# Expert results normalized batch by batch on VectorE, inside the turns of the linear attention

**Profiler page.** How to read it: one execution, slowest core, us unless ns; L and a number is a source line. 1 busy time by engine, 2 the same in 40 slices (tenths; PEclk the granted TensorE clock), 3 DMA queues, 4 the chain that set the end, 5 groups by cost and what they waited for, 6 DMA issues and landing times. The chain is left out here.

```text
span 917.9 us, 19421 instructions
## 1 busy us (share of the span) xinstructions
PE 783.4 (85%) x5733; PEld 614.5 (67%) x5734; DVE 550.4 (60%) x1870; ACT 428.1 (47%) x1033; POOL 333.6 (36%) x506
## 2 busy tenths in 40 slices
PE   6999999766859999999605869999999989999992
PEld 4888888534748888897202436677888767888881
DVE  3676678795424444555134756888788736655555
ACT  4777787201425555565001213357777844323221
POOL 1021122304726666664775623200000153443330
PEclk9999999988979999999856879999999999999997
DMA  7000000031999999996332300111111023744401
GB/s 265 2 2 2 1 2 25 30 121 47 356 282 363 380 362 372 343 326 229 98 103 74 92 4 14 36 37 34 32 38 36 15 84 71 181 116 107 99 0 47
DMA packets 73034, 110.77 MB, mean 121 GB/s; under 512 B 17328, under 2 KB 45804, under 8 KB 72798
## 3 DMA queue, kind: packets, MB, share of 16 engines
q1 hardware_dynamic: 45194, 73.81, 26.3%
q0 software_dynamic: 9456, 19.15, 6.7%
q10 hardware_dynamic: 18288, 16.65, 5.3%
HBM read 95.51 MB, written 19.57 MB: 125 GB/s over the span
## 5 line engine op out<-in xcount | busy, mean ns | idle before, releaser
L2455 POOL DMA_INDIRECT held<-token_rows,f x127 | 127.0, 1000 | 114.5 <-issue 77.9
L2315 POOL TENSOR_SCALAR newton<-agg 128x1 f32<-128x1 f32 x32 | 7.1, 222 | 287.3 <-DVE agg L1728 287.2
L1152 PE MATMUL ps<-shared 128*128 128x512 f32 x408 | 99.1, 392 | 0.0
L1913 DVE COPY f<-ps 96x128 f32<-96x128 f32 x127 | 36.5, 287 | 93.4 <-PE ps L1214 92.7
L1152 PEld LDWEIGHTS ps<-shared 128*128 128x128 f32 x408 | 76.3, 188 | 17.5 <-issue 1.5
L1654 ACT ACTIVATE held<-ps 128x256 f32<-128x256 f32 x127 | 48.7, 383 | 71.2 <-DMA slot_rows<-held 47.0
L2466 POOL DMA_INDIRECT held<-slot_rows,sidx x64 | 62.6, 978 | 31.8 <-issue 18.8
L1205 PE MATMUL ps<-wraw,e 128*128 128x192 f32 x256 | 56.6, 346 | 16.0 <-DMA wraw<-in_C_w 12.0
L1640 ACT ACTIVATE e<-ps 128x256 f32<-128x256 f32 x127 | 48.1, 378 | 39.9 <-PE ps L1195 39.9
L2052 DVE CUSTOM_DVE_ANT_0 ps<-ps,c_smask_bf 128x256 f32<-128x256 f32 x128 | 51.9, 447 | 14.8 <-PE ps L943 14.8
L1690 ACT ACTIVATE shared<-pT 128x512 fp32r<-128x512 f32 x34 | 21.5, 633 | 73.5 <-DVE pT L2254 73.5
(11 more groups left out here) (282 smaller groups left out, 2083.3 us busy)
## 6 DMA issues: line engine op xcount, KB each, us to landing
wraw<-in_C_w SPq DMA_DIRECT2D x64, 320.0 KB
held<-in_C_w SPq DMA_DIRECT2D x63, 320.0 KB
slot_rows<-held ACTq DMA_DIRECT2D x127, 128.0 KB
kbd<-combine_F SPq DMA_DIRECT2D x15, 512.0 KB
wraw<-in_F_w SPq DMA_DIRECT2D x17, 384.0 KB
kbd<-kbd SPq DMA_DIRECT2D x96, 32.0 KB, 1.9
held<-token_rows,f POOLq DMA_INDIRECT x127
kT<-kbd SPq DMA_DIRECT2D x48, 32.0 KB, 1.8
```

Source lines behind the costliest of these rows:

```text
L1152: mm = pe.matmul(GU[t][s], w[u][:, (c * 2 + s) * P:(c * 2 + s + 1) * P], xx[:, c, t * HALF:(t + 1) * HALF], start=(i == 0), stop=(i == 5))
L1913: dve.tensor_copy(hT2[i % 2][0:I0, :], ps[0:I0, 4 + i % 2, 0:P]).then_inc(S("S_ht"), 1)
L2455: pool.indirect_dma_start(xg[i % NX], None, token_rows, bass.IndirectOffsetOnAxis(tidx[:, i:i + 1], 0), bounds_check=T - 1, oob_is_err=False)\
```

**Old kernel.**

| what | value |
|---|---|
| median of 3 runs | 926.93 us (923.68 to 927.22) |
| the profiled execution's own time | 919.76 us |
| its span | 917.9 us |
| mean granted TensorE clock | 0.94 |
| busy PE / DVE / ACT / POOL | 85 / 60 / 47 / 36% of the span |
| from 450 to 490 us, busy PE / DVE / POOL | 0.34 / 11.08 / 29.00 us of 40 |
| granted clock from 450 to 470 and from 470 to 490 us | 0.58 and 0.50 |

**Computes.**

```python
# end of layer 0: 64 experts, top 8 of them for each token, post-norm
x = _layernorm(x + _L0_ffn_ref(x, gate_weight, gate_up_weights, down_weights))
# begin of layer 1: linear attention with rotary positions, chunks of 64 tokens, and its post-norm
q, k, v = (heads(x @ W.T + b) for ...)          # g = sigmoid(heads(x @ Wg.T + bg))
q, k = elu(apply_rope(q)) + 1, elu(apply_rope(k)) + 1
S, Z = S + k^T v, Z + sum(k)                    # chunk by chunk
out = g * (q S) / (q Z + 1e-6)
x = _layernorm(x + out @ Wo.T + bo)
```

**Modification.** Each batch is summed and normalized by itself on VectorE, with a seed from the bits of the variance and three Newton steps for the root. Batch 0 is done before D; batch `t+1` in turn `t`, ahead of the rotary of batch `t`. The gathers have four buffers, and GpSimd issues all of them in one row. Transposes and copies of the normalized rows go batch by batch too. The conversion of the biases moves from GpSimd to VectorE, at tile 48 of stage C, and the alibi rows of stage E are loaded by GpSimd after the roots of batches 3 to 5 of D instead of 0 to 2.

```diff
-        fin = [held1[:, u * TOP0 * D:(u + 1) * TOP0 * D] for u in range(2)]
+        fin = [m[:, u * TOP0 * D:(u + 1) * TOP0 * D] for m in (held1, held0) for u in range(2)]
...
+        def summed(b, what):
+
+            return TABLES + SUM["xn"] * b + SUM.get(what, what)
...  (TensorE)
+            def expert_x_T(b):
+
+                pe.wait_ge(S("S_tables"), summed(b, "xn"))
+                if b > 0:
+                    pe.wait_ge(S("S_xt"), NT + b)
+                if b > 1:
+                    pe.wait_ge(S("D_qf"), b - 1)
+                for c in range(C):
+                    mm = pe.transpose(ps[:, 2, D + c * P:D + (c + 1) * P], X[:, b, c * P:(c + 1) * P], ident[:, :])
+                mm.then_inc(S("S_xtr"), 1)
...
             loaded(pe, "D")
-            pe.wait_ge(S("xt"), nb("C", 5))
-            pe.wait_ge(S("brow"), 2)
+            pe.wait_ge(S("brow"), 3)
+            expert_x_T(0)
...
                 if at(t) is not None:
-                    if t == 4:
-                        pe.wait_ge(S("xt"), nb("C", 7))
+                    pe.wait_ge(S("S_xt"), NT + t + 1)
                     project(t)
...
                 if at(t - 3) is not None:
                     linear_project(t - 3)
+                if at(t + 1) is not None:
+                    expert_x_T(t + 1)
...
-            for b in range(4):
-                pe_keep_pace(pe, 0, 20)
...
+            pe_keep_pace(pe, 0, 60)
...  (VectorE)
+                if s == 48:
+                    biases()
...
         def expert_sums(dve, b):
...
+            t, v_, p_, t0 = fin[b % 4], *(newton8[:, n, b:b + 1] for n in (0, 1, 2))
+            dve.wait_ge(S(f"S_x{b % 4}"), GATHERED[b % 4] + 16 * TOP0 * (b // 4 + 1))
+            then(dve.tensor_tensor(t[:, 0:4 * D], t[:, 0:4 * D], t[:, 4 * D:8 * D], ALU.add), "half")
+            then(dve.tensor_tensor(t[:, 0:2 * D], t[:, 0:2 * D], t[:, 2 * D:4 * D], ALU.add), "quarter")
+            then(dve.tensor_tensor(t[:, 0:D], t[:, 0:D], X[:, b, :], ALU.add), "pair")
+            then(dve.tensor_tensor(t[:, 0:D], t[:, 0:D], t[:, D:2 * D], ALU.add), "z")
+            then(dve.bn_stats(stats8[:, b, :], t[:, 0:D]), "stats")
+            then(dve.bn_aggr(agg8[:, b, :], stats8[:, b, :]), "agg")
+            then(dve.tensor_scalar(v_, agg8[:, b, 1:2], EPS, None, ALU.add), "v")
+            then(dve.tensor_scalar(t0.bitcast(I32), v_.bitcast(I32), 1, None, ALU.logical_shift_right), "bits")
+            then(dve.tensor_scalar(p_.bitcast(I32), t0.bitcast(I32), -1.0, RSQRT, ALU.mult, ALU.add), "seed")
+            w_ = newton8[:, 4, b:b + 1]
+            then(dve.tensor_scalar(w_, v_, -0.5, None, ALU.mult), SUM["seed"] + 1)
+            for n in range(3):
+                then(dve.tensor_scalar(t0, p_, p_, w_, ALU.mult, ALU.mult), SUM["seed"] + 2 * n + 2)
+                q_, p_ = p_, (newton8[:, 3, b:b + 1], newton8[:, 1, b:b + 1], rstd8[:, b:b + 1])[n]
+                then(dve.scalar_tensor_tensor(p_, t0, 1.5, q_, ALU.add, ALU.mult), SUM["seed"] + 2 * n + 3)
+            dve.tensor_scalar(X[:, b, :], t[:, 0:D], agg8[:, b, 0:1], rstd8[:, b:b + 1], ALU.subtract, ALU.mult)\
+               .then_inc(S("S_tables"), 1)
...
                     linear_out(t - 2)
+                if at(t + 1) is not None:
+                    expert_sums(dve, t + 1)
...
                     rotary(t)
...
-                if t < 4:
-                    expert_sums(dve, 4 + t)
-                if t == 3:
-                    variances(dve, "C", 1)
-                    roots(dve, "C", 1)
-                    four_normalized(dve, "C", 1)
...
             dve_sparse(dve)
-            for b in range(4):
-                expert_sums(dve, b)
-            variances(dve, "C", 0)
-            roots(dve, "C", 0)
-            four_normalized(dve, "C", 0)
...
+            expert_sums(dve, 0)
             dve_linear_cross(dve)
...  (GpSimd)
             one_columns()
             for t in range(4, B + 4):
                 pool_rstd(pool, "D", t - 4, t % 2)
-                if t < 7:
-                    alibi_rows(t - 4)
+                if 7 <= t < 10:
+                    if t == 7:
+                        pool.wait_ge(S("S_tables"), summed(B - 1, "xn"))
+                        settle(pool)
+                    alibi_rows(t - 7)
...
-                if b >= 2:
-                    pool.wait_ge(S("z"), nb("C", b))
+                if b >= 4:
+                    pool.wait_ge(S("S_tables"), summed(b - 4, "xn"))
                     settle(pool)
...
-            for b in range(5):
-                token_slots(b)
-            pool.wait_ge(S("S_x0"), GATHERED[0] + 16 * TOP0 * 3)
-            pool_roots(pool, "C", 0)
-            for b in range(5, B):
+            for b in range(B):
                 token_slots(b)
-            pool.wait_ge(S("S_x1"), GATHERED[1] + 16 * TOP0 * 4)
-            pool_roots(pool, "C", 1)
+            for k in range(4):
+                pool.wait_ge(S(f"S_x{k}"), GATHERED[k] + 16 * TOP0 * 2)
```

More of the change, by code:

```diff
@@ L43 @@
 ROUND = 12582912.0
+RSQRT = float(0x5f3759df)
 KR = 100
@@ L235, in build @@
         endc = hold(1, 1)[0]
-        fin = [held1[:, u * TOP0 * D:(u + 1) * TOP0 * D] for u in range(2)]
+        fin = [m[:, u * TOP0 * D:(u + 1) * TOP0 * D] for m in (held1, held0) for u in range(2)]
+        SUM = {"half": 1, "quarter": 2, "pair": 3, "z": 4, "stats": 5, "agg": 6, "v": 7, "bits": 8,
+               "seed": 9, "xn": 17}
         hot = [held2[:, u * 1024:(u + 1) * 1024].bitcast(F16) for u in range(2)]
@@ L764, in sums @@
                     pe.wait_ge(S("D_qf"), b)
-                if b == 3:
-                    pe.wait_ge(S("xt"), nb("C", B + 1))
                 for c in range(C):
@@ L1038, in pe_linear_cross @@
                     queries(0)
-                if t == 4:
-                    expert_x_T(4)
                 if at(t) is not None:
-                    if t == 4:
-                        pe.wait_ge(S("xt"), nb("C", 7))
+                    pe.wait_ge(S("S_xt"), NT + t + 1)
                     project(t)
@@ L1046, in pe_linear_cross @@
                     keys_values(0)
-                if t == 4:
-                    expert_x_T(6)
                 if at(t - 1) is not None:
@@ L1448, in expert_x @@
             def expert_x(b):
[L1450 to L1453, removed]
+                act.wait_ge(S("S_xtr"), NT + b + 1)
+                act.activation(XT[:, :, tok(b)], ps[:, 2, D:2 * D].rearrange("p (c q) -> p c q", c=C), ACT.Copy)\
+                   .then_inc(S("S_xt"), 1)
             def linear_out_T(b):
@@ L1552, in act_linear_cross @@
                     high_queries(0)
-                if t == 4:
-                    expert_x(4)
+                if at(t) is not None:
+                    expert_x(t)
                 if at(t) is not None:
@@ L1559, in act_linear_cross @@
                     values_copy(0)
-                if t == 4:
-                    expert_x(6)
                 if at(t - 1) is not None:
@@ L1672, in act_sparse @@
                     y_copy(s - 2)
-            act.wait_ge(S("xtr"), nb("C", 4))
-            for c in range(C):
-                act.activation(XT[:, c, 0:HALF], ps[:, 2 * c, :], ACT.Copy).then_inc(S("xt"), 2)
+            act.sem_inc(S("xt"), B)
         def act_moe(act, L):
@@ L1913, in h_copy, with biases @@
                 dve.tensor_copy(hT2[i % 2][0:I0, :], ps[0:I0, 4 + i % 2, 0:P]).then_inc(S("S_ht"), 1)
+            def biases():
+                loaded(dve, "D")
+                dve.tensor_copy(rows96, braw[:, :]).then_inc(S("brow"), 1)
+                dve.wait_ge(S("brow"), 2)
+                dve.tensor_tensor(brow[32:33, :], braw[32:33, 0:5 * D], brow[32:33, :].bitcast(F32), ALU.subtract)\
+                   .then_inc(S("brow"), 1)
             dve.wait_ge(S("S_tables"), TABLE["expert_columns"])
@@ L1923, in dve_sparse, with then @@
                     hidden(s)
+                if s == 48:
+                    biases()
         def expert_sums(dve, b):
-            def then(ins, n):
+            def then(ins, what):
                 ins.then_inc(S("S_tables"), 1)
[L1930 to L1939, removed]
+                dve.wait_ge(S("S_tables"), summed(b, what))
+            t, v_, p_, t0 = fin[b % 4], *(newton8[:, n, b:b + 1] for n in (0, 1, 2))
@@ L2293, in _ @@
             dve_sparse(dve)
-            for b in range(4):
-                expert_sums(dve, b)
-            variances(dve, "C", 0)
-            roots(dve, "C", 0)
-            four_normalized(dve, "C", 0)
+            for name in ("z", "y", "xtr", "stats", "agg", "rstd", "xn"):
+                dve.sem_inc(S(name), B)
+            dve.sem_inc(S("newton"), 5 * B)
+            expert_sums(dve, 0)
             dve_linear_cross(dve)
@@ L2390, in pool_linear_cross @@
                 pool_low_tokens(pool, "E", b)
[L2392 to L2399, removed]
         def pool_low_tokens(pool, L, b):
@@ L2465, in token_slots @@
                     col = b * TOP0 + k
```

(11 more changed lines are left out.)

**Effect.** Faster: a run takes 0.89% less time than it did.

| kernel | median | runs | ratio to before (95% interval) |
|---|---|---|---|
| before | 925.53 us (923.26 to 927.22) | 6 | |
| after | 917.57 us (914.30 to 919.12) | 6 | 0.9911 (0.9889 to 0.9933) |

The change makes the kernel 8.0 us faster, 0.9%. So the size of the gain is read from the timed runs, and the profile is used for where it arises: the last rotary of linear attention starts at 560.38 us instead of 573.05, 12.7 us earlier, and the first scores of the window attention at 578.39 instead of 583.84 us, only 5.5 us earlier.

What follows compares the result with a forecast made beforehand. VectorE was taken to become the limit in linear attention's turns, with a wait for GpSimd's root. A gain of 14 us less about 5.5 returned leaves 8 to 9: 926.9 less 8.5 is about 918 us, range 907 to 927.

Steps and rivals of the forecast that it cites:

- A turn with a sum takes 13 to 14 us, and VectorE becomes the limit.: Linear attention's turns: 6.9 us of VectorE per batch sum and normalization plus 6.6 us other work, longer than the gather's 10.1.
- Some 7 us are lost waiting for that root.: First linear-attention row: VectorE, at about 518 us, waits some 7 us for GpSimd's root, which follows the last gathers.
- Three more turns put the last rotary at about 559 us.: End of linear attention: after the root wait, the last rotary comes at about 559 instead of 573.05 us, gaining 14.
- The late alibi rows return 5.5 us.: Before window attention's first scores: waiting for alibi rows behind the roots of batches 3 to 5 returns about 5.5 us.
- The strongest way to slower, a low TensorE clock in long turns.: Linear attention: exposed transposes and projections cost 2.5 us on each of eight turns, ending near 938 us; slower 0.12.
- stalls that go: Gathers before linear attention: two stalls of GpSimd, 2 and 4 us, disappear.

**Why the prediction was right, and where its steps missed.**

The prediction was 918 us, with 907 to 927; measured were 917.57 us. The mechanism held: linear attention starts early, and part of the gain is lost in a wait for GpSimd's first row root (the power of -1/2 of the variance) and in a wait for late alibi rows. That the total came so close is in part luck. The sum was 14 us gained at the last rotary of linear attention, 5.5 given back before the first scores of the window attention, 8.5 left. In the traced executions 12.7 us were gained and 7.2 given back, which leaves 5.5 at the first scores; the timed runs differ by 8.0 us, and the traced execution of before was 5.8 us below its median. One step failed and two terms were mis-sized.

**The main cause of the gain is that the turns of linear attention start after one normalized batch instead of four.** With this part alone undone (four batches normalized one by one before the first turn), everything else of the change kept, the kernel took 925.34 us, as the kernel before the change (ratio 1.0018, 0.9998 to 1.0037). In the trace the first rotary moves from 498.2 to 464.7 us, 33.5 us earlier, and 12.7 us of that are left at the last rotary. With the early start undone the last rotary was still 4.1 us earlier than before the change, so about 8.6 of the 12.7 us are its share.

*A turn with a sum takes 13 to 14 us, and VectorE becomes the limit.* This step failed for the first turns. A full turn took 12.65 us, and the first three, which have no output's residual yet, 11.6: a sum with its normalization is 6.2 us instead of 6.9, mostly since the ten small dependent steps come every 0.19 to 0.31 us, 2.27 us in all, where 0.27 us each had been taken from four-column steps of the kernel before. VectorE was nearly always busy in these turns, yet they did not set the time. It was done with them at 514.8 us and then stood still until 525.7, for the root of linear attention's first normalized rows. With three idle additions in the sums of six batches, which made a turn 1.0 to 1.2 us longer, the kernel took 918.77 us, 1.2 us more by its median (2.9 by the ratio to the kernel before), and that wait shrank from 10.9 to 6.1 us. The limit up to there is GpSimd in program order: 64 gathers, their landing, the clearing of columns, and only then a root whose input had been ready for 19 us. Behind the root VectorE was busy without a break but for 0.43 us, until the rotary at 547.8 us: in these two turns with a sum the step held.

*Some 7 us are lost waiting for that root.* It was the right wait, put at the right place: VectorE was to arrive at 518 us and go on at 525, and it went on at 525.7. Because it arrived at 514.8, the wait was 10.9 us. Most of it is a cost: with the root taken between the gathers of the last two batches the kernel took 908.28 us, 9.3 us less by the medians (7.5 by the ratios). The two misses, turns too long and a wait too short, cancelled, since both ended at GpSimd's root; that was luck.

*Three more turns put the last rotary at about 559 us.* Measured were 560.4. The last 12.6 us of this hold no sum: VectorE waited 1.55 us for ScalarE and 4.01 us for the last projection.

*The late alibi rows return 5.5 us.* The change issues them behind the roots of batches 3 to 5, and the first scores wait for all of them. The mechanism was right and the term too small; its parts, 3.8 us for a root and the issue of its rows and 2 us for their landing, make 5.8 already. Measured were 7.2 us from the end of batch 5's statistics (571.2 us) to the scores (578.4). The root and the issue took 3.5 of them, near the forecast, and another 3.5 us passed from the end of the issue to the scores, where 2 had been taken. The Trainium skill, page "DMA: Bandwidth & Descriptors", section "Anatomy of one DMA — SWDGE (gpsimd) path", gives such a transfer a fixed part of about 2.0 us. The median of the six 6 KB transfers here, from issue to landing, was 3.3 us, so the measurement decides. TensorE stood idle for 6.9 us of this time, and behind it the granted clock was 0.50 from 578.4 to 581.1 us, where the kernel before had 1.00 behind its first scores. Groups of queries came 0.85 us apart instead of 0.45, and the scores and queries there took 1.9 us longer. With the rows loaded at once the kernel took 909.46 us, 8.1 us less by the medians (6.7 by the ratios).

*The strongest way to slower, a low TensorE clock in long turns.* It came in part of the turns, and hardly cost anything there. The granted clock was 0.67 from 450 to 470 us, 0.92, 0.83 and 0.61 in the next three stretches of 20 us, and 0.97 from 530 to 550. TensorE's timeline after shows half of a projection at either speed:

```profile
470.37 3.36 PE L763 MATMUL ps<-arena,c_x_t 128*128 128x512 f32 x4
...
482.38 1.88 PE L763 MATMUL ps<-arena,c_x_t 128*128 128x512 f32 x4
```

Up to the rotary at 547.8 us VectorE found every projection done, as it ran beside a longer sum. Only ahead of the last rotary, where the turn has no sum, was VectorE's wait longer than before, 4.0 instead of 2.9 us: four groups of queries in front of the last projection ran 0.85 us apart instead of 0.45.

The prediction spoke of the four buffers only as stalls that go. With two buffers the kernel took 919.48 us and the wait for the root grew to 14.3 us, so they are likely worth about 2 to 4 us, through the end of the gathers and not through the sums.

With both waits mended the kernel took 899.47 us: the change as made leaves 18 us of its early start in two places of GpSimd's program order.

What stays open: behind the first scores the profiled executions of before and after come closer together, from 5.5 to 1.8 us at the end, while the timed medians differ by 8.0. The distance is still 5.0 us at the scores near 590 us, 3.5 at 612, 2.8 at 748, where the last mixture of experts begins, and 1.6 at 765. Two of these losses lie in stretches where only the execution of after had a lowered clock: 1.6 us in four groups of queries at 599 us (0.85 us apart instead of 0.45), and about 1.2 us from 748 to 765 us (granted clock 0.83 from 757 to 766, against 1.00 at the same work before). Whether these belong to the change or to the single executions is not shown.

**What to carry to other kernels.**

When work is moved ahead, follow every engine in its own program order up to the first result that the moved work needs: here a root of six tiny operations stood behind 64 gathers and cost 7 to 9 us, and a constant load behind three roots cost 7 to 8. An engine that is busy almost throughout is not yet the limit; look for the wait that ends its stretch, and test by adding work ahead of it: if the wait shrinks by as much and the time stays, the limit is elsewhere. Two wrong sizes on the two sides of one wait cancel, so a total that comes out right does not vouch for its terms.

**What the runs showed of the hardware.**

GpSimd's small operations were stretched while VectorE added rows in the same memory. In the kernel after, the second row root took place during the sum of batch 6; GpSimd's timeline, and then VectorE's:

```profile
529.14 1.14 POOL L2323 TENSOR_TENSOR newton<-newton 128x1 f32<-128x1 f32 x1
530.35 0.65 POOL L2324 TENSOR_TENSOR newton<-newton 128x1 f32<-128x1 f32 x1
531.08 0.37 POOL L2325 TENSOR_SCALAR newton<-newton 128x1 f32<-128x1 f32 x1
```

```profile
529.01 1.22 DVE L1934 TENSOR_TENSOR held<-held 128x1024 f32<-128x1024 f32 x1
530.26 0.69 DVE L1935 TENSOR_TENSOR held<-held 128x512 f32<-128x512 f32 x1
530.98 0.43 DVE L1936 TENSOR_TENSOR held<-held,c_x_rows 128x256 f32<-128x256 f32 x1
```

Operations that take 0.19 to 0.20 us in the root before it end within 0.1 us of VectorE's additions, one by one: 530.28 beside 530.23, 531.00 beside 530.95, 531.45 beside 531.41. The Trainium skill, page "SBUF — State Buffer", section "SBUF: two separate sides", says that VectorE and GpSimd take a shared pair of ports in turn, for a whole instruction, also where VectorE has two inputs in that memory and GpSimd reads it. The trace agrees: the next root, beside the sum of batch 7, was stretched in the same way (1.14, 0.64 and 0.38 us), and the one after it, beside no sum, was not (0.19 us each). Here a root grew from 2.0 to 3.9 us, in a place where nobody waited for it.
